# Extra identity products on the matrix engine of a four-layer transformer kernel

**Trace summary.** The page is one execution under the profiler, slowest core; times in us unless marked ns, Lnnn a source line. Parts: engine busy times, 40 slices in busy tenths (PEclk is TensorE's granted clock), DMA queues, the critical chain, the costliest instruction groups (busy, mean ns, idle before and its releaser), DMA issues. The chain is left out here.

```text
span 3266.6 us, 51263 instructions
## 1 busy us (share of the span) xinstructions
PE 3084.0 (94%) x18400; PEld 2490.4 (76%) x18400; DVE 2132.7 (65%) x5251; ACT 1576.3 (48%) x2551; POOL 76.0 (2%) x156
## 2 busy tenths in 40 slices
PE   6999999999998999989979999999999989998899
PEld 6999999987777444357879999999878764444687
DVE  5777777776665677454547777777767656774535
ACT  4555555553232566632335555555532325666322
POOL 0000000000001011000000000000000010110000
PEclk8999999999999798879989999999999997999899
DMA  1000000012420000032110000000124200000321
GB/s 55 20 20 19 19 19 19 20 49 62 111 82 23 1 1 1 1 102 86 62 33 21 20 19 19 19 19 20 49 62 117 79 20 1 1 1 1 103 68 55
DMA packets 119016, 122.60 MB, mean 38 GB/s; under 512 B 24640, under 2 KB 82752, under 8 KB 118848
## 3 DMA queue, kind: packets, MB, share of 16 engines
q1 hardware_dynamic: 118848, 120.39, 12.4%
HBM read 103.59 MB, written 16.78 MB: 37 GB/s over the span
## 5 line engine op out<-in xcount | busy, mean ns | idle before, releaser
L663 PE MATMUL heads0b_fill<-heads0b_w,xT_hi 128*128 128x384 f32 x1024 | 266.0, 340 | 11.6 <-DVE heads0b_w L937 11.6
L663 PE MATMUL heads0a_fill<-heads0a_w,xT_hi 128*128 128x384 f32 x1024 | 266.5, 341 | 1.0 <-DVE xT_lo L299 1.0
L702 PEld LDWEIGHTS heads0b_agg_ps<-heads0b_vn,heads0b_attn 128*128 128x128 f32 x2048 | 244.9, 193 | 14.8 <-DVE heads0b_attn L980 5.4
L702 PE MATMUL heads0b_agg_ps<-heads0b_vn,heads0b_attn 128*128 128x128 f32 x2048 | 251.1, 277 | 5.2 <-DVE heads0b_attn L980 3.0
L702 PEld LDWEIGHTS heads0a_agg_ps<-heads0a_vn,heads0a_attn 128*128 128x128 f32 x2048 | 243.1, 191 | 16.6 <-DVE heads0a_attn L980 7.3
L702 PE MATMUL heads0a_agg_ps<-heads0a_vn,heads0a_attn 128*128 128x128 f32 x2048 | 249.6, 276 | 6.3 <-DVE heads0a_attn L980 4.0
L980 DVE TENSOR_TENSOR heads0b_attn<-heads0b_aff 128x1024 f32<-128x1024 f32 x128 | 156.7, 1225 | 112.3 <-PE heads0b_agg_ps L702 67.7
L980 DVE TENSOR_TENSOR heads0a_attn<-heads0a_aff 128x1024 f32<-128x1024 f32 x128 | 156.8, 1225 | 111.9 <-PE heads0a_agg_ps L702 68.2
L663 PEld LDWEIGHTS heads0b_fill<-heads0b_w,xT_hi 128*128 128x128 f32 x1024 | 184.7, 190 | 13.4 <-DVE heads0b_w L937 12.1
L663 PEld LDWEIGHTS heads0a_fill<-heads0a_w,xT_hi 128*128 128x128 f32 x1024 | 184.7, 190 | 3.0 <-DVE xT_lo L299 1.2
L663 PE MATMUL heads0b_fill<-heads0b_w,xT_lo 128*128 128x384 f32 x512 | 172.5, 337 | 0.0
(11 more groups left out here) (526 smaller groups left out, 7303.5 us busy)
## 6 DMA issues: line engine op xcount, KB each, us to landing
heads0a_w_raw<-in_Wkv SPq DMA_DIRECT2D x15, 384.0 KB, 4.1
heads0b_w_raw<-in_Wkv SPq DMA_DIRECT2D x15, 384.0 KB, 4.0
gu0a_raw_gu<-in_gu_words SPq DMA_DIRECT2D x11, 512.0 KB, 4.6
gu0b_raw_gu<-in_gu_words SPq DMA_DIRECT2D x11, 512.0 KB, 4.6
out0a_wo_raw<-in_Wo SPq DMA_DIRECT2D x16, 256.0 KB, 4.0
out0b_wo_raw<-in_Wo SPq DMA_DIRECT2D x16, 256.0 KB, 4.3
heads0a_w_raw<-in_Wqg SPq DMA_DIRECT2D x15, 256.0 KB, 3.4
heads0b_w_raw<-in_Wqg SPq DMA_DIRECT2D x15, 256.0 KB, 3.3
```

The costliest lines, as they stand in the source:

```text
L663: mm = pe.matmul(out, xT[x][:, k, j * P:(j + 1) * P], w[y][:, k, :], start=(k == 0 and (x, y) == PAIRS[0]), stop=(k == KD - 1 and (x, y) = ...
L702: mm = pe.matmul(agg_ps[:, t, :], attn[j % 2][:, t * P:(t + 1) * P], vn[e][:, j, :], start=(j == 0 and t % HALF == 0), stop=(j == NT - 1), ...
```

**Old kernel.**

| | before |
|---|---|
| median of 3 runs, us | 3260.25 (3255.22 to 3283.8) |
| profiled execution, us | 3268.54 |
| its span, us | 3266.6 |
| PE busy | 3084.0 us, 94%, 18400 matmul instructions |
| PE weight loads busy | 2490.4 us, 76% |
| DVE busy | 2132.7 us, 65% |
| ACT busy | 1576.3 us, 48% |
| mean granted PE clock | 0.949 |

**Task.**

```python
x = x + ln(cosine_attention(ln(x)))   # 16 heads, dk 64, dv 128, attn = relu(1 - r (1 - sim))^2
x = x + ln(rms(fp4_swiglu(ln(x))))    # hidden 1408, weights unpacked from 4-bit words
x = x + ln(causal_attention(ln(x)))   # 32 heads of 16 in 8 groups, softmax over the keys
x = x + ln(ternary_swiglu(ln(x)))     # hidden 1408
```

**Change tried.** A helper `stir` issues n products of the 128x128 float32 identity with itself into a given PSUM bank. No result of theirs is read. They are put at seven places, all in the instruction stream of the matrix engine alone: around the first projections and transposes of the first attention (18 in batch a, 24 in b); in the opening turn of the second attention from step 6 on (two to five in a step, 75 in a batch); in its last turn, one in each step from step 3 on (21), after a wait for all row maxima, and 4 ahead of its final transposes; two behind each of the 8 tile transposes of the output projection (16); and 30 at the end of batch a.

```diff
+def stir(pe, out, ident, n):
+
+    for _ in range(n):
+        pe.matmul(out, ident[:], ident[:], start=True, stop=True)
...
         else:
+            stir(pe, agg_ps[:, 0, :], ident, 6)
             for j in range(NT):
                 project(0, j, 0)
+        stir(pe, agg_ps[:, 0, :], ident, 6)
         transposes_qk(0, 0, NT)
+        stir(pe, agg_ps[:, 0, :], ident, 12)
         transposes_qk(0, 1, NT + 3)
...
                 if g + 1 < G1 and (g >= 0 or n >= EARLY):
                     pass1(g + 1, n // NP1, n % NP1)
+                if g < 0 and n >= EARLY + 2:
+                    stir(pe, sum_ps[:, 0:P], ident, P1[n % NP1][3] // P + 1)
+                if g + 1 == G1 and n == 3:
+                    pe.wait_ge(s_max, 2 * NP1 * PAIR * G1 + BANKS)
+                if g + 1 == G1 and n >= 3:
+                    stir(pe, p1_ps[0][:, 0:P], ident, 1)
...
                 weigh(G1 - 1, s)
+        stir(pe, p1_ps[0][:, 0:P], ident, 4)
         for x in TAIL:
...
             ctx_transposes(t)
+            stir(pe, self.y_ps[-1][:, 0:P], self.K["ident"], 2)
         for t in range(NT):
             product(t)
...
                         down.tensor(pe)
+                        if enter:
+                            stir(pe, tr_ps[0][:, 0:P], K["ident"], 30)
```

**Forecast.** In the opening VectorE was taken to nearly set the pace; elsewhere, products filling idle time would buy clock. Sum: 2 x (6 - 4 - 3 - 2) - 4 = -10 us, so 3250 us, range 3220 to 3272.

**Outcome.** About level: a run takes 0.44% more time than it did.

The changed kernel takes 3276.86 us (median of 20 runs, 3256.5 to 3291.37), the kernel before 3260.4 us (20 runs, 3254.58 to 3283.8). The ratio is 1.0044 with a 95% interval of 1.0028 to 1.0061: about 14 us slower.

A forecast was written before the change was run, and what follows sets the result against it.

The forecast's parts named there:

- A product takes 0.24 us at full clock: From the first attention: one float32 product, two instructions, keeps the matrix engine 0.24 us at full clock, estimated 0.5 at half.
- The opening costs 6 us a batch: Second attention's opening: 75 products, 18 us at full clock, exceed the matrix engine's idle time; 6 us charged per batch.
- Clock behind the opening gives 4 us back: After the opening products, some 30 us at clock 0.50 should run at 1.00, speeding ScalarE's exponentials: about 4 us back.
- The last turn and the output projection save 5 us a batch: Per batch: last turn minus 3 us (6 back from clock, 3 paid for 25 products), output projection 2 more.
- The border and the prologue save 4 us: Between batches the matrix engine idles at 0.50; 30 products fit there, batch b starts faster: some 4 us in all.
- The strongest rival: Opening and last turn pay products at half clock, some 12 us more per batch: about 3290 us; chance of slower 0.07.

**Why the prediction was wrong.**

The main cause of the outcome, about 14 us slower, is the 75 products in each opening turn of the second attention. With these alone the kernel took 3277.13 us against 3261.41 of before (35 runs beside it), as slow as the whole change; with all products but these it took 3264.26, no measurable difference. They lengthen each opening from 44.8 to 47.0 us without them to 51.6 to 55.7, although the clock rises. The 75 products take 16.4 us of the matrix engine at full clock. In the opening of batch a its idle time took up 3.9 us of them (44.8 us with 35.4 busy became 51.6 with 46.1 busy); the engine's other work, done faster, gives back some 5.7 (16.4 less the 10.7 by which the busy time grew), an estimate from these numbers; 6.8 us are left as a longer opening.

The forecast was 10 us faster: 4 us lost in the two openings (6 paid and 4 won back in each) and 14 us won in all other places. Two steps of it failed. The 14 us were not there: all other places together came out at 3264.26 - 3261.41 = +2.9 us, which is no measurable difference. And the openings' loss was too small: with their products alone the kernel lost 15.7 us and not 4. The traces show 9 of them, as each opening became 8.1 us longer and 3.7 came back behind it; the rest stays open. That the change stays within 1% came true, but not by this sum.

The steps, one by one:

- *A product takes 0.24 us at full clock.* Right: doubling the 75 products made each opening 16.4 us longer, 0.219 us a product. The Trainium skill, "FP8 and Floating Point Precision", section TensorE Precision Notes, says that true float32 takes 4 passes through the array; an estimate from it, 4 x 128 columns at 2.4 GHz, is 0.213 us, and the measurement agrees.
- *The opening costs 6 us a batch.* Right in kind, too small: in six traced openings with 75 products it was 6.8 to 7.0 us four times and 10.5 and 10.8 twice, 8.1 on average, against the trace of before. In the two long ones the opening ran longer at half clock (mean clock 0.85 instead of 0.93). Two openings of batch b without products took 47.0 us in other kernels, so a part of the 10.5 and 10.8 is not the products' own.
- *Clock behind the opening gives 4 us back.* About right as a mean, 3.7 us, but not steady: three times the clock fell again and 0.7 to 0.9 us came back, three times it held, for most of the stretch or all of it, and 5.9 to 7.6 came back.
- *The last turn and the output projection save 5 us a batch.* Wrong, and the larger part of the 14 us. With products the last turn stays at 0.98 to 1.00 and takes 41.6 to 42.1 us in eight traced turns; in the eight without them it took 39.4 to 39.6 at 0.91 six times and 46.0 at 0.72 to 0.73 twice. So the products cost 2.5 us in the usual case and win 4 in the other, about 1 us lost on average. The forecast had two things wrong. It took the turn of batch a, at half clock for more than half of its time, as the rule; the one of batch b stood at 0.91 already. And it took the pace of one stretch, 7 ScalarE operations in 3 us, as what full clock gives; a turn without products at 0.91 does 54 in 39.4 us, 4.1 in 3 us, and with products the turn shows 4 and 5. With the last turn's products alone the kernel took 3266.77 us, ratio 1.0012 (0.9992 to 1.0031). The output projection was not tried alone, but the traces show it longer with its products, 34.0 to 34.8 us in batch a and 36.1 in b in three traces, against 33.5 to 33.8 and 34.8 to 35.0 in the five without: about 1 us lost where 2 were to be won.
- *The border and the prologue save 4 us.* About half of it: from the end of batch a to the first attention scores of batch b the three traces with these products take 57.9 to 59.6 us, the five without 60.1 to 60.4; in the prologue of batch a it is 31.7 to 32.2 against 31.9 to 33.4. Together that is some 2 us, from single traces.
- *The strongest rival, slower because the clock is not lifted, 3290 us.* The direction came true, by the other mechanism: the clock was lifted and its price was higher than its worth. With 31 products instead of 75 in the opening alone the clock did stay at 0.50, the openings took 54.0 and 54.3 us, and the kernel 3280.75.

Another estimate goes by the mean clocks of all runs. The times of the kernel before follow the mean granted clock of the run, 0.01 of clock going with 21.8 us (a straight line through 35 runs, correlation 0.98). Its mean is 3262.5 us at 0.9525. The changed kernel's 28 runs have 3275.7 us at 0.9697. At that clock the line gives 3262.5 - 1.72 x 21.8 = 3225.0, so by it the products add 51 us and the clock brings 38. By the same line the opening's products alone (3278.3 us at 0.9593) add 31 us and get 15 back, the others (3264.7 at 0.9615) add 22 and get 20 back. At 0.219 us each the bills are 33 us for the 150 of the openings and 34 for the other 154, so nearly all of the first and two thirds of the second would lie on the path. These shares carry the line beyond the clocks of before (0.944 to 0.959) and take 0.01 of clock to be worth the same wherever it is won, which no run shows.

What stays open: in the traces the openings and the stretches behind them account for 9 us on average against the trace of before (8 against all three traces without products there) and 11 in the execution near the median, and the whole is 14 to 16. Where the rest lies is not shown; no trace here is of one of the longest runs. The clock of the other stages is a candidate that the mean clocks leave standing. Taking all time at 1.00 or 0.50, a run of before is at half clock for 310 us on average (twice 1 - 0.9525, of its span), one with the opening's products alone for 267, which is 43 less; but the traces have 64 us less in the openings and the stretches behind them. So, as an estimate, some 20 us more at half clock lie elsewhere, worth about 7 us by the line above, and the scatter of the runs makes this uncertain by half.

**What to carry to other kernels.**

Filler work on the matrix engine to raise its clock is priced like any other work: it is free only in time that the engine really stands idle at the clock it will then have. A stretch in which another engine nearly sets the pace can gain little from the clock; no run here had the opening at full clock without products, so how much it could gain is not shown. Compare a stage's products at full clock with the idle that its present row shows, and try the stages one at a time: here one place lost 16 us and all the others together brought none. Read every instance of a stage before a pace is taken from one: here the last turn of one batch ran at 0.73 and that of the other at 0.91. A mean clock that rises (0.953 to 0.970) is no evidence of a faster kernel.

**What the hardware showed that was not expected.**

- With 31 products in the opening the matrix engine's row shows 13.00 busy of 13 us and a clock of 0.50; with 75 the same stage goes to 1.00. A full busy column did not mean that the clock rises. The Trainium skill, "TensorE: Matmul & The Clock Gate", section Part 1, says that "the default state is throttled, and activity releases the throttle"; the run with 75 agrees, the one with 31 shows that the busy column doesn't tell when.
- After an opening at full clock the next 26 us fell back to a mean clock of 0.55 in three of six traces and kept 0.88 to 1.00 in the others, with the same instructions.
- The time of a run follows its mean clock closely: in the five kernels with twelve runs or more 0.01 of clock goes with 20 to 24 us, correlation 0.97 to 0.98. So single executions of one kernel differ by 35 us, and the first trace of the changed kernel, its shortest run, looked 12 us faster than the one of the kernel before.
